# A graph network of four layers: one pass over the nodes instead of two, and edge layers in target order with diagonal coefficient matrices

**Trace summary.** The page is one execution under the profiler, slowest core; times in us unless marked ns, Lnnn a source line. Parts: engine busy times, 40 slices in busy tenths (PEclk is TensorE's granted clock), DMA queues, the critical chain, the costliest instruction groups (busy, mean ns, idle before and its releaser), DMA issues. The chain is left out here.

```text
span 3019.8 us, 25264 instructions
## 1 busy us (share of the span) xinstructions
PE 1705.7 (56%) x7247; PEld 1292.1 (43%) x7247; DVE 1253.8 (42%) x3812; ACT 781.5 (26%) x1368; POOL 1015.1 (34%) x841
## 2 busy tenths in 40 slices
PE   4632777777224444677777777756465545546433
PEld 2522666666222222454555545534333334435333
DVE  5865444443447884334433344300270033008422
ACT  0112333333002222433334333334142211212100
POOL 0034222222116560222222222255106630752576
PEclk9975777777555556899999999989697767778777
DMA  3023333332105552011111111144333242323322
GB/s 95 0 77 121 129 128 128 128 116 111 45 14 156 157 146 77 32 52 56 56 56 51 47 56 50 43 145 130 108 133 117 68 132 78 112 72 122 117 87 78
DMA packets 164103, 273.91 MB, mean 91 GB/s; under 512 B 38627, under 2 KB 123932, under 8 KB 158331
## 3 DMA queue, kind: packets, MB, share of 16 engines
q1 hardware_dynamic: 132241, 200.81, 20.5%
q0 software_dynamic: 31744, 71.65, 7.9%
HBM read 141.20 MB, written 140.59 MB: 93 GB/s over the span
## 5 line engine op out<-in xcount | busy, mean ns | idle before, releaser
L1902 DVE TENSOR_TENSOR_SCAN big<-big,PS 128x512 f32<-128x512 f32 x60 | 73.2, 1261 | 523.4 <-PE PS L479 523.4
L789 DVE TENSOR_TENSOR xs<-xs,PS 128x1024 f32<-128x1024 f32 (+1 forms) x80 | 96.1, 1201 | 459.9 <-PE PS L497 459.9
L763 POOL TENSOR_TENSOR xs<-xs,bias_b 128x1024 f32<-128x1024 f32 (+1 forms) x40 | 92.5, 2313 | 547.6 <-ACT xs L461 547.6
L506 PE MATMUL PS<-big,wr 128*128 128x512 f32 (+1 forms) x480 | 225.1, 613 | 79.0 <-issue 51.0
L479 PE MATMUL PS<-ident,big 128*128 128x128 f32 x688 | 111.7, 319 | 273.5 <-DMA big<-H_d,srec 109.5
L497 PE MATMUL PS<-w,xh 128*128 128x256 f32 x628 | 230.2, 545 | 0.0
L479 PEld LDWEIGHTS PS<-ident,big 128*128 128x128 f32 x688 | 94.0, 165 | 292.0 <-DMA big<-H_d,srec 113.5
L615 POOL TENSOR_TENSOR xh<-xh,bias_b 128x1024 f32<-128x1024 f32 (+1 forms) x40 | 93.3, 2333 | 354.8 <-ACT xh L461 354.7
L497 PE MATMUL PS<-wr,big 128*128 128x256 f32 x788 | 193.2, 401 | 23.1 <-DVEq L790 21.8
L497 PEld LDWEIGHTS PS<-w,xh 128*128 128x128 f32 x628 | 178.5, 292 | 38.3
L479 PE MATMUL PS<-ident,xs 128*128 128x128 f32 x628 | 98.5, 307 | 168.3 <-ACT xs L461 168.3
(11 more groups left out here) (305 smaller groups left out, 3288.8 us busy)
## 6 DMA issues: line engine op xcount, KB each, us to landing
xt_d<-xs SPq DMA_DIRECT2D x39, 1056.0 KB, 6.3
H_d<-big SPq DMA_DIRECT2D x40, 512.0 KB, 3.3
xh<-in_x SPq DMA_DIRECT2D x39, 512.0 KB, 4.1
xs<-xt_d SPq DMA_DIRECT2D x39, 512.0 KB, 5.0
out<-xs SPq DMA_DIRECT2D x39, 512.0 KB, 2.9
big<-m_d SPq DMA_DIRECT2D x30, 512.0 KB, 4.8
H_d<-h SPq DMA_DIRECT2D x30, 512.0 KB, 2.9
big<-H_d SPq DMA_DIRECT2D x10, 512.0 KB, 3.9
```

Source lines behind the costliest of these rows:

```text
L506: last = pe.matmul(ps[:, f * 512:f * 512 + n * P], w[:, c * D + f * P:c * D + (f + 1) * P], hT[:, c * 512:c * 512 + n * P], start=(c == 0) ...
L763: pool.tensor_tensor(tiles(whole(g), n), tiles(whole(g), n), row.unsqueeze(1).to_broadcast([P, n, D]), ALU.add)\
L789: link(dve.tensor_tensor(whole(g), whole(g), psY[:, 0:size(g) * D], ALU.add))
L1902: last = dve.tensor_tensor_scan(aT[u][:, c * 512:(c + 1) * 512], m.keepb[:, g * 512:(g + 1) * 512], ps0[:, c * 512:(c + 1) * 512], frm, AL ...
```

**Starting point.**

| what | before |
|---|---|
| three executions, median (lowest to highest) | 3019.57 us (3012.93 to 3024.37) |
| the profiled execution, its span | 3022.5 us, 3019.8 us |
| PE, PEld busy | 1705.7 us (56%), 1292.1 us (43%) |
| DVE, ACT, POOL busy | 1253.8 us (42%), 781.5 us (26%), 1015.1 us (34%) |
| mean granted TensorE clock | 0.785 |
| DMA packets, moved | 164103, 273.91 MB |

**Reference program.**

```python
h = jnp.maximum(_layernorm(x, axis=-1), 0.0)
x = x + _L0_gnn_ref(h, ...)   # attention: xh = h @ W, softmax over each target's edges and a self loop
h = jnp.maximum(_layernorm(x, axis=-1), 0.0)
x = x + _L1_gnn_ref(h, ...)   # per relation r: sum of norm_e * h[src], then block-diagonal W_r (8 blocks of 32x32)
h = jnp.maximum(_layernorm(x, axis=-1), 0.0)
x = x + _L2_gnn_ref(...)      # two rounds: out = sum_r mean_r(h[src]) @ W_r + h @ root + bias,
                              # W_r = sum_b comp[r, b] * basis[b], 4 bases of 256x256
h = jnp.maximum(_layernorm(x, axis=-1), 0.0)
x = x + _L3_gnn_ref(h, ...)   # h @ W1.T + b1 + mean(h[src]) @ W2.T + b2
```

**Change tried.**

`nodes` replaces `open_nodes` and `close_nodes`: one software-pipelined pass runs all of a group's three layer norms and four products, and stores the input of the edge layers (`hn_d`, `yn_d`) on the way. In step k the engines work on stages of different groups (k+2 down to k-3). The 16-column logit products are merged into the product with `w0` (272 columns). `gat` no longer normalises source rows or scatters records. `layer` replaces `spread` and `collect`: edges stay in target order; Pool makes for each tile of 128 edges J diagonal 128x128 matrices that hold coefficients per relation (J = 8, layer 1) or per basis (J = 4, layers 2 and 3); TensorE multiplies the gathered rows by them, ScalarE moves the results from a ring of four banks to SBUF, and TensorE accumulates over j the products with all relations' blocks, or all bases. The mixing of weights per relation and the tables `wt_d`, `m_d`, `rr_d` fall away.

```diff
@@ small_weights @@
-            for l in range(2):
-                sp.wait_ge(wmixed[l], 1)
-                sp.dma_start(m.wt_d[l + 1].rearrange("(r p) c -> p r c", p=P),
-                             mixed[l].rearrange("p (r c) -> p r c", r=R)).then_inc(stored, 16)
+            sp.dma_start(m.bd_d, bd).then_inc(stored, 16)
...
@@ counts @@
+            norm = m.srec[:, :].bitcast(F32).rearrange("p (t c) -> p t c", c=RW)[:, :, 3]
+            dve.tensor_tensor(by8(m.coef[0][:, :]), by8(oh), bc(norm, R), ALU.mult)
+            for l in range(2):
+                to4 = m.coef[1 + l][:, :].rearrange("p (t b) -> p t b", b=NB)
+                comp = m.comps_b[:, l * R * NB:(l + 1) * R * NB].rearrange("p (r b) -> p b r", b=NB)
+                for b in range(NB):
+                    link(dve.tensor_tensor(by8(mixes), by8(oh),
+                                           comp[:, b, :].unsqueeze(1).to_broadcast([P, ET, R]),
+                                           ALU.mult))
+                    link(dve.tensor_reduce(to4[:, :, b], by8(mixes), AX_X, ALU.add))
+                dve.tensor_tensor(to4, to4, bc(sel, NB), ALU.mult)
...
@@ the new node pass: vector, scalar, tensor programs @@
+def nodes(nc, sem, m):
...
+            for k in STEPS:
+                if live(k - 3):
+                    add(2, k - 3, closed, "w")
+                if live(k + 2):
+                    g = k + 2
+                    dve.wait_ge(xin_in[g % NX], (g // NX + 1) * 16)
+                    measure(0, g, each(xin[g % NX])[0:size(g)])
+                if live(k):
+                    dve.wait_ge(xout, 2 * (k + 1))
+                    dve.wait_ge(biased[0], k + 1)
+                    after(dve, biased[1], k - 1)
+                    after(dve, hs[1], k - 1)
+                    link(dve.tensor_tensor(x1(k), tiles(whole(xin[k % NX], k), size(k)),
+                                           tiles(xt[k % 2])[:, 0:size(k), D:2 * D], ALU.add))
+                    dve.sem_inc(added[0], 1)
+                    measure(1, k, x1_rows(k))
+                if live(k + 2):
+                    scale(0, k + 2)
+                if live(k):
+                    scale(1, k)
+                if live(k - 1):
+                    add(1, k - 1, prods, "t")
+                    measure(2, k - 1, each(xw[(k - 1) % NW])[0:size(k - 1)])
+                    scale(2, k - 1)
...
+            for k in STEPS:
+                if live(k + 1):
+                    normal(0, k + 1, each(xin[(k + 1) % NX])[0:size(k + 1)], h0)
+                if live(k):
+                    xh_out(k, 0)
+                if live(k - 1):
+                    turned_out(1, k - 1, hT1, firsts, k - 1)
+                if live(k):
+                    xh_out(k, 1)
+                if live(k + 2):
+                    root(0, k + 2)
+                if live(k - 2):
+                    normal(2, k - 2, each(xw[(k - 2) % NW])[0:size(k - 2)], h2)
+                if live(k - 1):
+                    g = k - 1
+                    act.wait_ge(firsts, g + 1)
+                    after(act, prods, g)
+                    after(act, turned, turn_no.get(("y", g - 1), 0))
+                    for c in range(2):
+                        last = act.activation(
+                            part(yT, size(g))[:, c, :],
+                            part(psB[use_no["f", g] % NB_PS], size(g))[:, c, :], ACT.Relu,
+                            bias=m.b0col[:, c:c + 1])
+                    last.then_inc(relus, 1)
+                if live(k):
+                    root(1, k)
+                if live(k - 2):
+                    turned_out(2, k - 2, hT2, closed, k - 2)
+                if live(k):
+                    normal(1, k, x1_rows(k), h1[k % 2])
+                if live(k - 1):
+                    g = k - 1
+                    act.wait_ge(turned, turn_no["y", g])
+                    after(act, ystored[g % 2], g // 2 * 16)
+                    act.activation(whole(yrow[g % 2], g), whole(psT, g), ACT.Copy).then_inc(tout, 1)
+                if live(k + 1):
+                    turned_out(0, k + 1, hT0, opened, 2 * (k + 1))
+                if live(k - 1):
+                    root(2, k - 1)
...
+            def open_half(g, z):
+                ps = space("ab"[z], g)
+                pe.wait_ge(tout, turn_no[0, g])
+                for i, t in enumerate(half(g, z)):
+                    for c in range(2):
+                        last = pe.matmul(ps[:, i * 512:i * 512 + WX],
+                                         hT0[:, c * 512 + t * P:c * 512 + (t + 1) * P],
+                                         m.w0[:, c * WX:(c + 1) * WX], start=(c == 0), stop=(c == 1))
+                last.then_inc(opened, 1)
...
+            for k in STEPS:
+                if live(k):
+                    open_half(k, 0)
+                if live(k - 1):
+                    turn_rows(1, k - 1, h1[(k - 1) % 2])
+                if live(k):
+                    open_half(k, 1)
+                if live(k - 1):
+                    ps = space("f", k - 1)
+                    pe.wait_ge(tout, turn_no[1, k - 1])
+                    times_turned(pe, hT1, m.wr[0], ps, size(k - 1), firsts)
+                if live(k - 2):
+                    turn_rows(2, k - 2, h2)
+                if live(k - 1):
+                    ps = space("t", k - 1)
+                    pe.wait_ge(relus, k)
+                    times(pe, yT, m.wr[1], ps, size(k - 1), prods)
+                    after(pe, tout, turn_no["y", k - 1] - 1)
+                    turn_rows_back(pe, m, yT, psT, turned, size(k - 1))
+                if live(k - 2):
+                    close_half(k - 2, 0)
+                if live(k + 1):
+                    turn_rows(0, k + 1, h0)
+                if live(k - 2):
+                    close_half(k - 2, 1)
...
@@ gat @@
-            def static_stats(g):
-                ln_stats(dve, link, m, each(gs[g % 2]), st[1], mv[1])
-
-            def static_scales(g):
-                after(dve, hs[1], g - 1)
-                ln_scales(dve, link, mv[1], ln[1][g % 2], G, scales[1])
...
@@ the new edge layer @@
+def layer(nc, sem, m, k):
...
+    table, idx, coef = ((m.hn_d[0:N + EP, :], m.idx[0], m.coef[0]), (m.hn_d, m.idx[1], m.coef[1]),
+                        (m.yn_d, m.idx[0], m.coef[2]))[k - 1]
+    made_d, made_at = ((m.hn_d, N + EP), (m.yn_d, N), (m.H3_d, 0))[k - 1]
...
+            def diagonals(g):
+                after(pool, turned, 8 * UNITS * (g - 1))
                 for t in range(G):
+                    at = (g * G + t) * J
+                    last = pool.tensor_tensor(
+                        dg[g % 2][:, t * J * P:(t + 1) * J * P].rearrange("p (j e) -> p j e", j=J),
+                        m.ident[:, :].unsqueeze(1).to_broadcast([P, J, P]),
+                        bc(coef[:, at:at + J], P), ALU.mult)
+                last.then_inc(diags, 1)
...
+            def evacuate(y):
+                if not 0 <= y < 2 * EG:
+                    return
+                after(act, prods, y - 1 if k == 1 else y // 2 - 1)
+                for n, t, z in banks(y):
+                    act.wait_ge(turned, n + 1)
+                    act.activation(filled(y)[:, 4 * z:4 * z + 4, t * P:(t + 1) * P],
+                                   ring[n % RING].rearrange("p (j e) -> p j e", j=4), ACT.Copy)\
+                        .then_inc(tout, 1)
...
+            def spread(y):
+                if not 0 <= y < 2 * EG:
+                    return
+                g = y // 2
+                pe.wait_ge(rows_in[g % NR], 64 * (g // NR + 1))
+                pe.wait_ge(diags, g + 1)
+                for n, t, z in banks(y):
+                    c = y % 2 if k == 1 else z
+                    o = t * J * P + (z * 512 if k == 1 else 0)
+                    after(pe, tout, n - RING + 1)
+                    pe.matmul(ring[n % RING], rows[g % NR][:, t * D + c * P:t * D + (c + 1) * P],
+                              dg[g % 2][:, o:o + 512], start=True, stop=True).then_inc(turned, 1)
+            def product(g):
+                if g == 0:
+                    pe.wait_ge(w_in, 16 if k == 1 else 32)
                 after(pe, scanned, g)
+                if k != 2:
+                    after(pe, otout, min(g - 1, EG))
+                for c in range(2):
+                    y = 2 * g + c if k == 1 else 2 * g + 1
+                    pe.wait_ge(tout, (y + 1) * 2 * TILES)
+                    for j in range(8):
+                        if k == 1:
+                            w = wb[:, c * R * P + j * P:c * R * P + (j + 1) * P]
+                        else:
+                            w = wb[:, j * D + c * P:j * D + (c + 1) * P]
+                        last = pe.matmul(ps0[:, c * 512:(c + 1) * 512], w, filled(y)[:, j, :],
+                                         start=(j == 0), stop=(j == 7))
+                    if c == 1 or k == 1:
+                        last.then_inc(prods, 1)
...
+            spread(0)
+            for g in range(EG + 2):
```

(235 more changed lines are left out.)

868 lines of the change are left out of this document (252 added, 616 removed).

**After the run.** Change in run time: -17.5%.

The kernel takes 2491.8 us (2490.1 to 2494.3) against 3020.0 us (3012.9 to 3024.4) before: a ratio of 0.825, 95% interval 0.824 to 0.827, 528 us less. The prediction had 2700 us, 2550 at the least.

The account below looks back on a forecast made before the run. It expected TensorE to be nearly always busy and to set the time. From 3020 us it took 365 for the merged node pass and 68 for attention and weights, and added 115 for edge layers: about 2700 us, range 2550 to 2840.

Parts of the forecast that it names:

- TensorE's work per group of four tiles: In the merged node pass: 14.1 us, some 5.5 us and 1.2 us, about 21 us of TensorE work per group.
- The 14.1 us of the second pass: TensorE's busy time per group in the old pass for the two static layers (564.0/40), carried into the new pass.
- The first product: The attention product in the node pass: some 5.5 us per group, from 9.2 us at clock 0.75, less narrow logit products.
- the turn back: In the node pass, TensorE's turning back of tiles, put at 1.2 us per group.
- ScalarE and VectorE would not stop TensorE for long: In the node pass: about 15 us of work each per group, with hand-overs shifted by a step.
- filling the pipeline: Fill of the node pass, put at 65 us on top of 40 groups of 22.5 us.
- weights and attention: Weight stage 33 us less without mixing or storing weights per relation; attention about 35 us less without norm, stores and scatter.
- The edge layers: The three edge layers get 115 us dearer: 995 us, of which 880 us are groups, against 882 us before.
- TensorE's 512-column passes: In the edge layers, 0.475 us per pass, giving some 34, 26 and 28 us per group in layers 1, 2 and 3.
- fill and tails: In the edge layers, 115 us on top of the groups' 880 us.
- Pool's diagonals: In the edge layers, Pool's diagonal matrices take under 10 us a group and hide under TensorE's work.

**Why the prediction was right in its direction and too high by 208 us.**

The main cause of the gain is the node pass: put alone into the old kernel it takes it from 3020.4 to 2456.3 us. Two passes with TensorE idle for 399 of 1330 us have become one of 764 us in which it is idle for 53. The prediction, 2700 us with a range of 2550 to 2840, named that mechanism and the side on which the time would fall; its sizes were off.

**The step that failed: the size of TensorE's work per group of four tiles, put at about 21 us, and with it 22.5 us for a group and 965 us for the pass.** A group takes 18.5 us, and in it TensorE is busy 17.9 us (178.9 us in ten groups, at a granted clock of 1.00). The 14.1 us of the second pass (the later layers') were its busy time at a granted clock of 0.91, carried over as if that were a fixed amount of work. In the new pass the same products and transposes take 12.5 us, from start to start; scaled by its clock, as was done for the first product, the old figure would have been 14.1 x 0.91 = 12.8 by estimate. The first product (the opening pass's) with its transposes was put at 5.5 us and takes 4.6, the turn back at 1.2 and takes 0.9. The other 1.5 us were put down for waiting, and 0.57 us are seen in each group: that ScalarE and VectorE would not stop TensorE for long was right (put at 15 us of work each per group, they are busy 12.9 and 13.4). And filling the pipeline costs about 764 - 40 x 18.5 = 24 us, not 65. That is 201 us too many in one term, 160 in the groups and 41 for the fill. Two more terms missed, weights and attention by 43 us too much gain and the edge layers by 59 us too much loss; that these nearly cancel is luck. The Trainium skill says in "Trainium Kernel Development and Optimization", Performance Expectations, that matmul busy time is a bad measure of how far a kernel is from its limit, because matmuls are pipelined. The traces agree that it is no measure to go by: with the old opening pass's wait filled by unread matmuls, the same 16 product passes were busy 3.70 us in place of 5.04. The reason seen here is the clock; no run here tests the pipelining.

**Clock or waits?** Both, and the waits more: 346 of the 566 us that the node pass gained are idle time of TensorE. The old opening pass waited 3.57 us per group for VectorE's sum, and the pass ran at a granted clock of 0.75. Four unread matmuls in the wait held the clock at 0.98 and saved 115 us of the kernel. With two, the product started 3.73 us behind the first added matmul, as with four, so the chain through ScalarE, which moves the turned tile and then the product, and VectorE, which sums, keeps a group at 9.9 us even at the upper level of the clock. In the new pass, putting two normalisations back into the step in which TensorE turns their tiles took the kernel from 2491.8 to 2708.3 us: 216 us for nothing but the order, 157 of them idle time of TensorE and 60 longer busy time at a clock of 0.93 in place of 0.98. Taking the 16 logit columns out of the wide product again cost 73 us. These shares aren't a sum, as a wait can also move the clock; how the remaining part of the 566 us splits was not tried.

**Attention was to take 35 us less and the weights 33 us less: it was 16 and 9.** In the weight stage the mixing did go (VectorE busy 37.7 to 5.5 us), but Pool's 40 record scatters, which run from 192.5 to 242.9 us of the stage's 190 to 249, now end last; VectorE is done at 213.2. That was to be read from the old trace, where the same scatters ran until 245.7 us and Pool was busy 42.9 us of the 68. In attention VectorE's work fell by 46 us (214.5 to 168.6) and the stage by 16: by the trace it now waits 3.2 us in each of the ten groups for TensorE's matmuls in mid-group, where it hardly waited before, which is about the 30 us between the two. Whether TensorE's low clock there (0.52, and 0.51 before) is the reason was not tried.

**The edge layers were to get 115 us dearer: it was 56.** The mechanism, that TensorE's 512-column passes set the time, holds: after the first wait TensorE is without pause, 290.0 of 290 us in the middle of layer 1, and the layers went from 882 to 938 us. The passes were put at 0.475 us, a mean of stretches at lower clocks, and took 0.434 and 0.452; groups return every 32.7, 24.9 and 25.8 us in layers 1, 2 and 3, where 34, 26 and 28 were forecast, although layer 1's two sets of transposes (0.9 us each) had not been counted. Again a busy time at a lower clock was taken for work. That makes 46 of the 59 us; the other 13 lie in fill and tails, 104 us in place of 115, and in rounding. Pool's diagonals were to take under 10 us a group and hide under TensorE: they take 7.5 us in layer 1 and 4.0 in the others, and hide but for the first of each layer, which TensorE awaits for some 17, 13 and 13 us with the gathers ahead of it.

**What to carry to other kernels.**

When a change closes an engine's gaps, don't add up its busy time of before: take each instruction's time from a stretch in which the engine ran without a pause at full clock, and count instructions. Then look at every wait of that engine for what it waits for: if the work that ends the wait could be done a step earlier, on an engine with room, moving it can cost nothing (ScalarE was busy 512 us of the node pass either way) and was worth 216 us here. And time the parts of a change apart where barriers allow it: the edge layers' new form was a loss of 56 us inside a gain of 528, and the old form beside the new node pass is the faster kernel (2456.3 against 2491.8 us).

**What the runs showed of the hardware that was not expected.**

A short wait was enough to bring the granted clock down. With 1.85 us of waiting in a group of some 13 us, the clock was 1.00 during the wait itself and 0.53 and 0.50 in the two stretches of 3 us after it: TensorE was busy without a gap by then, and paid for the pause late. With the whole wait filled, the clock was 1.00 in the same stretch of the group. Halving the pause from 3.57 to 1.85 us so gave back only some 18 us of the 115. Waits of 0.57 us per group left the clock at 1.00. The Trainium skill describes in "TensorE: Matmul & The Clock Gate", What's actually happening, that the throttled state is the default and activity releases it; the two levels agree with the rows here, 0.50 and 1.00. The mean clock of a pass hides such falls: the old second pass has a mean of 0.91, and there too the clock was 0.61 in the 2.4 us behind a pause of 4.01 us and 0.79 in the 3.7 us after that, then 1.00 for the rest of its group of some 20 us, which has a pause of 1.42 us in it. Nor does the length of a single pause tell what the clock will do: with two normalisations put back into the step of their transposes, the same pause of 2.67 us was followed in one group by transposes at 1.00, which took 1.09 us, and in the next by transposes at 0.57, which took 1.80.
